# Expert-weight cast copies spread as two per chunk of layer 0, and the second norm's scales in four small operations

**Profile.** How to read it: one execution, slowest core, us unless ns; L and a number is a source line. 1 busy time by engine, 2 the same in 40 slices (tenths; PEclk the granted TensorE clock), 3 DMA queues, 4 the chain that set the end, 5 groups by cost and what they waited for, 6 DMA issues and landing times.

```text
span 2671.0 us, 45581 instructions; the slowest of 8 cores (2636.5 to 2671.0 us)
## 1 busy us (share of the span) xinstructions
PE 2250.7 (84%) x14306; PEld 1145.3 (43%) x14306; DVE 1233.2 (46%) x2398; ACT 1538.6 (58%) x1587; POOL 527.3 (20%) x494
## 2 busy tenths in 40 slices
PE   0227968999748889837789999999999999999999
PEld 0123434444324445413354444444445555555457
DVE  3344333333312321159965555555555555555634
ACT  1444313333102223245529999999998888888972
POOL 2332111111024434333301111111111111111110
PEclk9998989999979999979999999999999999999999
DMA  9657988774297888668733121212122232221235
GB/s 194 222 209 79 119 152 140 135 142 112 103 310 267 263 290 199 200 216 262 255 111 67 46 54 39 55 46 53 40 53 70 62 82 56 80 68 52 72 109 194
DMA packets 165199, 352.40 MB, mean 132 GB/s; under 512 B 60759, under 2 KB 77143, under 8 KB 161134
## 3 DMA queue, kind: packets, MB, share of 16 engines
q1 hardware_dynamic: 113774, 197.30, 24.1%
q0 software_dynamic: 36224, 124.93, 23.8%
q10 hardware_dynamic: 14976, 27.27, 2.7%
HBM read 396.56 MB, written 123.81 MB: 195 GB/s over the span
## 4 chain that ended last, share of the span: by engine, by line
PE 69%; DMA 12%; DVE 7%; issue 3%; ACT 3%; DVEq 3%; SPq 1%; POOL 1%; another core or an unknown queue 0%; ACTq 0%; POOLq 0%
PE pbH L1201 15%; PE pbH L1189 10%; PE pbH L1150 9%; PE pbH L761 7%; DMA wsl<-wb,widx 6%; DMA xt<-x 5%; PE pbH L1174 5%; PE pbH L572 4%; PE pbH L1162 4%; PE pbH L612 4%; PE pbH L601 4%; PE pbH L616 2%; ACT sexp L1254 1%; DVE x1r L911 1%; PE pbH L1154 1%
## 5 line engine op out<-in xcount | busy, mean ns | idle before, releaser
L1254 ACT ACTIVATE sexp<-pbH,ebs 128x1024 bf16<-128x1024 f32 x1024 | 1072.2, 1115 | 166.4 <-PE pbH L1189 138.4
L1201 PE MATMUL pbH<-sexp,va 128*128 128x512 bf16 x2048 | 526.0, 379 | 1.3 <-DVE raw L1325 1.0
L761 PE MATMUL pbH<-wsl,xgT 128*128 128x512 bf16 x1280 | 306.9, 396 | 61.5 <-DMA wsl<-wb,widx 54.2
L1189 PE MATMUL pbH<-qx,kx 64*128 64x512 bf16 x2048 | 316.0, 381 | 15.6 <-ACT sexp L1254 14.2
L774 ACT CAST yb<-pbH 128x1024 bf16<-128x1024 f32 x80 | 81.0, 1012 | 332.4 <-PE pbH L761 300.9
L1150 PE MATMUL pbH<-xn,wqk_b 128*128 128x256 bf16 x2048 | 268.7, 275 | 2.8 <-SPq L239 2.2
L1201 PEld LDWEIGHTS pbH<-sexp,va 128*128 128x128 bf16 x2048 | 193.5, 98 | 144.2 <-issue 12.1
L1330 DVE RECIPROCAL rec<-rec 128x128 f32<-128x128 f32 x256 | 241.0, 943 | 7.6 <-DMA rec<-raw 7.5
L1150 PEld LDWEIGHTS pbH<-xn,wqk_b 128*128 128x128 bf16 x2048 | 180.7, 98 | 119.5 <-issue 100.1
L761 PEld LDWEIGHTS pbH<-wsl,xgT 128*128 128x128 bf16 x1280 | 125.7, 101 | 210.1 <-issue 87.9
L797 DVE COPY xgT<-pbH 128x1024 bf16<-128x1024 bf16 x80 | 55.3, 691 | 323.0 <-PE pbH L748 296.1
(11 more groups left out here) (197 smaller groups left out, 2671.5 us busy)
## 6 DMA issues: line engine op xcount, KB each, us to landing
xt<-x SPq DMA_DIRECT2D x64, 512.0 KB, 6.1
wb<-Wr POOLq DMA_DIRECT2D x16, 2048.0 KB
yd<-yb ACTq DMA_DIRECT2D x80, 256.0 KB
x1d<-xt SPq DMA_DIRECT2D x32, 512.0 KB, 4.1
x1p<-x1d SPq DMA_DIRECT2D x32, 512.0 KB
x1f<-x1r SPq DMA_DIRECT2D x32, 512.0 KB, 4.4
xr<-x1f SPq DMA_DIRECT2D x64, 256.0 KB
rec<-raw SPq DMA_DIRECT2D x128, 128.0 KB, 2.2
```

Of the source, the lines that this page charges most:

```text
L761: m = e.matmul(out=K.pb[2 * (i % 2) + half][:], lhsT=K.xgT[:, i % 4, kg, :], rhs=K.wsl[:, i % NS, kg * 1024 + half * 512:kg * 1024 + half ...
L1189: m = e.matmul(out=K.pb[2 * (t % 3) + half][:], lhsT=K.kx[rows, u % 2, lay, jb * 128:(jb + 1) * 128], rhs=K.qx[rows, u % 2, lay, c * TC:(c ...
L1201: m = e.matmul(out=K.pb[6][:], lhsT=K.va[:, (u // 2) % 2, jb, u % 2, 64 * h:64 * h + 128], rhs=K.sexp[:, t % 4, half * 512:half * 512 + 51 ...
L1254: e.activation(out=K.sexp[:, t % 4, :], in_=K.pbH[t % 3][:, 0:1024], func=AF.Exp, bias=K.ebs[:, u % 2, 4 * h + c:4 * h + c + 1]).then_inc( ...
```

**Timings so far.**

| | before |
|---|---|
| time, median of 3 (lowest to highest) | 2677.42 us (2671.27 to 2852.58) |
| profiled execution | 2673.14 us |
| its span, slowest core (all cores) | 2671.0 us (2636.5 to 2671.0) |
| PE, DVE, ACT, POOL busy | 84%, 46%, 58%, 20% |
| chain that ended last: PE, DMA, DVE | 69%, 12%, 7% |
| first and last issue of a cast copy | 212.8 us, 634.9 us |
| routing ends, layer 0 ends, combine ends (about) | 204 us, 735 us, 1372 us |

**Reference program.**

```python
# layer 0 (one chunk of 2048 tokens per sequence, so only the initial weights act on the output)
xn = layernorm(x)
q  = l2_normalize(rms_norm(xn @ wq.T))                    # 4 heads of 256
o  = W1 @ (silu(W0 @ q) * (W2 @ q))                       # per head
routed = sum over the top 2 of 16 experts of g * (xn @ Wr[e].T + br[e])
x  = x + o + xn + routed + (xn @ (Ws[0] + Ws[1]).T + bs) / 2
# layer 1
xn = layernorm(x)
x  = x + attention(rms_norm(xn)) @ w_out + xn @ (ternary(weight) * alpha).T + bias
```

**Patch.** In layer 0 the 16 copies are issued one at a time by other signs: the even copy of a chunk waits for the first pair of query blocks of that chunk (p_q), the odd one for the lengths in chunk 0 (p_st) and in later chunks for the second token tile that runs in the chunk (p_tk). Each is followed by its four scatters without a further wait. In the combine stage seven small VectorE operations with five drains between them become four with two drains; two of the reciprocals are made as one operation on a wider tile. The scaling of alpha by 1/32 and the scale of 1024 in a ScalarE square root go.

```diff
-    for s in range(2 * NT):
-        wait(e, K.p_h, s - 8)
-        if s % 4 == 0:
-            x = s // 4
-            e.dma_start(out=K.wb[tok(x), :]..., in_=K.Wr[tok(x), :]...).then_inc(K.wcast, 16)
-        e.indirect_dma_start(out=K.invd[:, :], ...).then_inc(K.i_sc, 16)
+    for x in range(NE):
+        ch = x // 2
+        if x % 2 == 0:
+            e.wait_ge(K.p_q, 4 * ch + 1)
+        elif ch == 0:
+            e.wait_ge(K.p_st, 1)
+        else:
+            e.wait_ge(K.p_tk, 4 * ch - 2)
+        e.dma_start(out=K.wb[tok(x), :]..., in_=K.Wr[tok(x), :]...).then_inc(K.wcast, 16)
+        for s in range(4 * x, 4 * x + 4):
+            e.indirect_dma_start(out=K.invd[:, :], ...).then_inc(K.i_sc, 16)
     e.wait_ge(K.wcast, 16 * NE)
...
-        e.activation(out=K.sd1[:, two], in_=K.mv1[:, two, 1], func=AF.Sqrt, bias=K.cbias[:, 0:1])
-        e.activation(out=K.sv1[:, two], in_=K.mv1[:, two, 1], func=AF.Sqrt, scale=1024.0).then_inc(K.a_sq, 1)
+        e.activation(out=K.sd1[:, j, 0, :], in_=K.mv1[:, two, 1], func=AF.Sqrt, bias=K.cbias[:, 0:1])
+        e.activation(out=K.sv1[:, two], in_=K.mv1[:, two, 1], func=AF.Sqrt).then_inc(K.a_sq, 1)
...
     def scales(j):
         e.wait_ge(K.a_sq, j + 1)
-        e.reciprocal(out=K.sp1[:, two], in_=K.sd1[:, two])
+        e.scalar_tensor_tensor(out=K.sd1[:, j, 1, :], in0=K.sd1[:, j, 0, :], scalar=1e-12 / 32, in1=K.sv1[:, two], op0=ALU.mult, op1=ALU.max)
         e.drain()
-        e.tensor_tensor(out=K.sv1[:, two], in0=K.sv1[:, two], in1=K.sp1[:, two], op=ALU.mult)
+        e.reciprocal(out=K.inv1[:, j], in_=K.sd1[:, j])
         e.drain()
-        e.tensor_scalar(out=K.sv1[:, two], in0=K.sv1[:, two], scalar1=1e-12, scalar2=None, op0=ALU.max)
-        e.drain()
-        e.reciprocal(out=K.c1[:, two], in_=K.sv1[:, two])
-        e.tensor_scalar(out=K.sf1[:, two], in0=K.sv1[:, two], scalar1=K.alph[:, 0:1], scalar2=None, op0=ALU.mult)
-        e.drain()
-        e.scalar_tensor_tensor(out=K.sp1[:, two], in0=K.sp1[:, two], scalar=32.0, in1=K.c1[:, two], op0=ALU.mult, op1=ALU.mult)
-        e.drain()
-        e.scalar_tensor_tensor(out=K.nb1[:, two], ..., in1=K.sp1[:, two], op0=ALU.mult, op1=ALU.mult).then_inc(K.v_sp, 1)
+        e.scalar_tensor_tensor(out=K.sf1[:, two], in0=K.sd1[:, j, 1, :], scalar=K.alph[:, 0:1], in1=K.inv1[:, j, 0, :], op0=ALU.mult, op1=ALU.mult)
+        e.scalar_tensor_tensor(out=K.nb1[:, two], ..., in1=K.inv1[:, j, 1, :], op0=ALU.mult, op1=ALU.mult).then_inc(K.v_sp, 1)
```

More of the change, by code:

```diff
@@ L191, in alloc @@
             r("mv1", [128, NT, 2], F32)
-            r("sd1", [128, NT], F32)
+            r("sd1", [128, NT // 2, 2, 2], F32)
+            r("inv1", [128, NT // 2, 2, 2], F32)
             r("sv1", [128, NT], F32)
-            r("sp1", [128, NT], F32)
             r("nb1", [128, NT], F32)
             r("sf1", [128, NT], F32)
-            r("c1", [128, NT], F32)
             r("x1r", [128, 8, 1024], F32)
@@ L266, in pool_setup @@
     e.wait_ge(K.v_pos, 1)
-    for s in range(2 * NT):
-        wait(e, K.p_h, s - 8)
-        if s % 4 == 0:
-            x = s // 4
-            e.dma_start(out=K.wb[tok(x), :].rearrange("p (a b) -> (p a) b", b=2048), in_=K.Wr[tok(x), :].rearrange("p (a b) -> (p a) b", b=2048)).then_inc(K.wcast, 16)
-        e.indirect_dma_start(out=K.invd[:, :], out_offset=bass.IndirectOffsetOnAxis(ap=K.posx[:, s % 2, s // 2:s // 2 + 1], axis=0),
-                             in_=K.toki[:, s // 2:s // 2 + 1], in_offset=None).then_inc(K.i_sc, 16)
+    for x in range(NE):
[6 more added lines that the diff above has]
+            e.wait_ge(K.p_tk, 4 * ch - 2)
+        e.dma_start(out=K.wb[tok(x), :].rearrange("p (a b) -> (p a) b", b=2048), in_=K.Wr[tok(x), :].rearrange("p (a b) -> (p a) b", b=2048)).then_inc(K.wcast, 16)
+        for s in range(4 * x, 4 * x + 4):
+            e.indirect_dma_start(out=K.invd[:, :], out_offset=bass.IndirectOffsetOnAxis(ap=K.posx[:, s % 2, s // 2:s // 2 + 1], axis=0),
+                                 in_=K.toki[:, s // 2:s // 2 + 1], in_offset=None).then_inc(K.i_sc, 16)
     e.wait_ge(K.wcast, 16 * NE)
@@ L298, in dve_setup @@
     e.tensor_scalar(out=K.gp[:], in0=K.gp[:], scalar1=1.0, scalar2=None, op0=ALU.add)
-    e.tensor_scalar(out=K.alph[:], in0=K.alph[:], scalar1=1.0 / 32, scalar2=None, op0=ALU.mult)
     for g in range(G):
@@ L873, in act_combine @@
             wait(e, K.p_tx, n - 3)
-            e.activation(out=K.xrt[:, n % 4, :], in_=K.x1r[:, n % 8, :], func=AF.Identity, bias=K.nb1[:, n:n + 1], scale=K.sp1[:, n:n + 1]).then_inc(K.a_xr, 1)
+            e.activation(out=K.xrt[:, n % 4, :], in_=K.x1r[:, n % 8, :], func=AF.Identity, bias=K.nb1[:, n:n + 1], scale=K.inv1[:, j, 1, n % 2:n % 2 + 1]).then_inc(K.a_xr, 1)
         turned(2 * j)
@@ L921, in scales @@
         e.wait_ge(K.a_sq, j + 1)
-        e.reciprocal(out=K.sp1[:, two], in_=K.sd1[:, two])
+        e.scalar_tensor_tensor(out=K.sd1[:, j, 1, :], in0=K.sd1[:, j, 0, :], scalar=1e-12 / 32, in1=K.sv1[:, two], op0=ALU.mult, op1=ALU.max)
         e.drain()
-        e.tensor_tensor(out=K.sv1[:, two], in0=K.sv1[:, two], in1=K.sp1[:, two], op=ALU.mult)
+        e.reciprocal(out=K.inv1[:, j], in_=K.sd1[:, j])
         e.drain()
-        e.tensor_scalar(out=K.sv1[:, two], in0=K.sv1[:, two], scalar1=1e-12, scalar2=None, op0=ALU.max)
-        e.drain()
-        e.reciprocal(out=K.c1[:, two], in_=K.sv1[:, two])
-        e.tensor_scalar(out=K.sf1[:, two], in0=K.sv1[:, two], scalar1=K.alph[:, 0:1], scalar2=None, op0=ALU.mult)
-        e.drain()
-        e.scalar_tensor_tensor(out=K.sp1[:, two], in0=K.sp1[:, two], scalar=32.0, in1=K.c1[:, two], op0=ALU.mult, op1=ALU.mult)
-        e.drain()
-        e.scalar_tensor_tensor(out=K.nb1[:, two], in0=K.mv1[:, two, 0], scalar=-1.0, in1=K.sp1[:, two], op0=ALU.mult, op1=ALU.mult).then_inc(K.v_sp, 1)
+        e.scalar_tensor_tensor(out=K.sf1[:, two], in0=K.sd1[:, j, 1, :], scalar=K.alph[:, 0:1], in1=K.inv1[:, j, 0, :], op0=ALU.mult, op1=ALU.mult)
+        e.scalar_tensor_tensor(out=K.nb1[:, two], in0=K.mv1[:, two, 0], scalar=-1.0, in1=K.inv1[:, j, 1, :], op0=ALU.mult, op1=ALU.mult).then_inc(K.v_sp, 1)
     def ternary(j):
```

**Predicted.** TensorE was taken to set the pace in layer 0 and VectorE's chain in the combine stage. From 2677 us, 20 (reload), 3 (chunk 0 wait) and 10 (scales) came off, giving about 2644 us, between 2627 and 2664 us.

**Effect.** Change in run time: -1.4%.

| | before | after |
|---|---|---|
| time, median (lowest to highest, 6 runs each) | 2671.95 us (2670.41 to 2852.58) | 2639.44 us (2633.30 to 2899.18) |
| ratio after to before, 95% interval | | 0.9862 (0.9842 to 0.9881) |
| span of the profiled execution, slowest core | 2671.0 us | 2631.4 us |
| first query of layer 0 to its last token tile, median of 8 cores | 512.5 us | 491.2 us |
| from there to the last eviction of the expert blocks | 405.0 us | 411.1 us |

Ratios and the times of experiments leave out executions in which the cores of a die ran at a lower clock; the highest times in the table are such. The kernel is 1.4% faster, about 37 us by the ratio, and it was predicted at 2644 us.

The account below looks back on a forecast made before the run.

Parts of the forecast that it names:

- The 20 us for the reload: Layer 0: a token tile's 36.44 us wait for its reload of x goes, giving back about 20 us.
- The reason given for it: Layer 0: about four copies out by 316 us instead of seven, so early reloads no longer queue behind a pile.
- The 3 us for the wait of unknown origin in chunk 0: Layer 0, chunk 0: with one of the first three copies gone, 3 us of a 6.79 us wait come back.
- The last copy, later within layer 0: Layer 0: the last copy moves some 20 us later, to about 60 us before the layer ends, which should still do.
- The 10 us for the scales: Combine stage, VectorE: scales fall from 1.73 to about 0.8 us a pair, 14 us over 16 pairs, 10 us counted.
- The strongest way to the other side: Layer 0: the copy beside token tiles delays one reload per chunk, 20 us in seven chunks, about 2784 us; slower by over 2%: 0.05.

**Why the prediction was right.**

**The main cause.** In the old order five cast copies went out before chunk 1 of layer 0 and two more during it, and the token tiles' stores and reloads of x had to move beside them. While copies are out, their queue and that of the stores and reloads move packet for packet: on core 7 before, 48 packets moved on each from 350 to 366 us, 1.57 MB of copies and 0.20 MB of stores and reloads. At that pace the 128 packets of one token tile take about 43 us (an estimate, 16 us times 128/48). The reload in the chain took 28 to 42 us from issue to landing on the eight cores, TensorE stood idle for 20.4 us in chunk 2 (core 7), and that chunk took 79.9 us where the others take about 60. In the new order about one copy is out at a time (issued 23 and 36 us apart, landed in 23 us), no reload is waited for, and chunk 2 takes 59.4 us. With the new order of copies alone layer 0 fell from 512.5 to 489.4 us and the kernel took 0.9908 of its time (0.9881 to 0.9936). With the new scales alone the combine stage fell from 210.1 to 194.0 us and the kernel took 0.9923 (0.9897 to 0.9950). The two parts lie in different stages and add up within their intervals to the 0.9862 measured for both.

**The 20 us for the reload: right.** The prediction saw a reload of 36.44 us in the chain before and priced it not by its own length but by that of its chunk, 81 us against 61 us for the next, since TensorE works on through part of it. The median chunk gave back 20.5 us, and TensorE's idle time of 2.91 and 17.52 us in that chunk says the same. One reading was wrong and cost nothing: the 36.44 us were called the wait of a token tile, but they run from the reload's issue to its landing; VectorE stood idle for reloads for 30.0 us, at three token tiles.

**The reason given for it: right in the main, but too coarse.** The prediction counted how many copies were out by a certain time, seven against four. What counts is how many are still on their way while a store and a reload run. The old order let copies go at the steps of the fast weights (the old signs), the new one at queries and token tiles (the new signs). With the old places kept, but the copies moved later so that at most the tail of two overlapped the reloads, layer 0 took 489.5 us, as with the new places. With the old places and three copies sent within 12 us near the end, a new reload of 24 to 34 us stood in the chain of every core. With the new order but both copies of a chunk sent together, layer 0 took 510.9 us; with the new order and every copy three places early, 554.1 us, and the kernel 1.0155 times as long. So neither the queries nor the token tiles are a good place in themselves.

**The 3 us for the wait of unknown origin in chunk 0: about right, by luck.** The prediction counted 3 us of a wait of 6.79 us without knowing its cause. The wait appeared on three of eight cores before (6.2 to 7.1 us) and on none after; the median of chunk 0 fell by 1.4 us, that of core 7 by 5.8 us. With the new scales and the old copies, three at the start, it was there on four cores (5.3 to 8.0 us); with two copies at the start on three (4.6 to 5.3 us); with one on none. So it hangs on the early copies, but what was waited for is not shown by the trace.

**The last copy, later within layer 0: harmless, as said.** It was to go out some 20 us later. On core 4 it went out at 640.8 us (613.5 us before), 58 us before the last token tile, and no wait for it is in the chain at the end of layer 0. The expert blocks took 411.1 us in the profile after and 405.0 us before, but 404.9 us with the copies alone, so the 6 us are not a cost of the later copy; what they are stays open.

**The 10 us for the scales: too small, from a sum that rested partly on a wrong row.** The prediction took pieces of 1.73 us a pair in the chain for the scales. They are a drain that stands behind two ternary operations, and they are still 1.72 us long after. The scales themselves took 1.50 us a pair and take 0.69 us, so the pair's period fell by 0.81 us, from 11.94 to 11.13 us. That this is close to the predicted 0.9 us is luck: it was 1.73 less 0.8 us, both a little too long. The 75 ns for a drain in it are not in the row that was named, which gives 1.5 us of idle time for 16 operations, 94 ns each; the gaps in the timeline are 70 to 90 ns. The prediction then lowered 14 us to 10 us for waits at the stage's ends. That was wrong: 16 pairs at 0.81 us are 13 us, and the stage gave back 14.8 us with both parts and 16 us with the scales alone. The 2 to 3 us beyond 13 lie in the spread between traces: six other traces with the old scales gave 207.4 to 208.3 us for the stage, not 210.1 us.

**The strongest way to the other side did not come.** It was that a copy beside the token tiles would hold up one reload in every chunk, to 2784 us. The copy did slow the transfers beside it: the stores' median landing went from 4.0 to 4.6 us before to 15.8 to 18.6 us after (cores 0 to 3, whose landings are all in the trace), and the reloads of tiles of the next chunk took 20.2 us (median). But these landed at least 11.8 us before they were needed. Only one reload of a chunk is needed in the same chunk, the one issued behind its first token tile, and the odd copy goes out only behind the second: on core 4, in chunk 2, this reload was issued at 335.09 us and landed 6.5 us later, and the copy followed at 340.33 us. Of the 43 such reloads whose landing the trace has, none took over 7.9 us. With both copies of a chunk sent ahead of the token tiles it was this reload that came late, up to 31.6 us behind its issue.

**How the engines were shared.** The Trainium skill's page "DMA: Bandwidth & Descriptors", section "Queues, rings and completion order", states that each DMA engine goes round-robin between the queue rows that have work, switching at packet boundaries. The traces agree, if the packets that the profile counts are those of the page: 48 packets against 48 beside the early pile. Turns are not equal shares, since a packet of the copy is eight times as large, and the 64 packets of a copy leave turns for only half of a tile's 128. So of the 211 stores and reloads that were issued in the new kernel while a copy was out (six cores whose landings are in the trace), none landed before the copy, but 0.6 to 9.8 us behind it. None took over 27.6 us, with a copy drained after 23.2 us (median, core 4); beside the early pile the slowest took 65.8 us.

**What to carry to other kernels.**

Price a transfer that stands in the chain of waits by the length of the stage's step with and without it, and then look at what was outstanding on the DMA engines when it was issued, and which of the transfers is needed soonest. Large background copies are best let out one at a time, each when the one before has landed and behind the issue of the transfer that is needed next; a count of copies let through at once, harmless in steady state, makes a pile at the start and wherever their signs come close together. In a stage that one engine paces, the small operations between its large ones count in full, and a long drain in the chain can belong, as here, to the operations that were at work ahead of it.

**What the runs showed of the hardware.**

How far one kind of transfer can hold up another on the same core. A 512 KB store of a token tile landed in 2.6 us at best, a reload in 3.7 us. With about one cast copy out at a time the slowest took 27.6 us, with the early pile of the old order 65.8 us (core 2), and with every copy three signs early 81.2 us (core 0). While copies were out, the two queues moved packet for packet, 48 packets of 32 KB against 48 of 4 KB in 16 us (core 7 before); with a copy gone, the stores' and reloads' queue moved 818 packets, 2.98 MB, in 8 us (core 4 after). The copies slow each other too: 23.2 us (median, core 4) one at a time, 25 and 34 us for the first and second of a pair 7.5 us apart (medians, core 5 of the run with the old signs and two a chunk), and up to 95.2 us when all go out three signs early.
